# Folding the keys of sixteen latent-attention heads into query weights, and spreading late routing weights by DMA, in a two-layer decoder kernel

### What is the reference?

```python
def _L0_ffn_ref(h, gate_w, gu_w, dp_w, sh_gate_w, sh_up_w, sh_down_w, sh_gate1_w):
    logits = x @ gate_w.T                               # 64 experts
    topv, topi = jax.lax.top_k(logits, 8)
    rw = softmax(topv)
    W = zeros((N, 64)).at[arange(N)[:, None], topi].set(rw)      # routing weights
    gu = einsum('nh,eih->nei', x, gu_w)
    gate, up = gu[..., :64], gu[..., 64:]
    inter_w = silu(gate) * up * W[:, :, None]
    out = einsum('nei,ehi->nh', inter_w, dp_w)
    ...                                                 # plus one shared expert with a sigmoid gate

def _L1_xattn_ref(hidden_q, kv_c, Wq, w_kc_q, w_kc_kv, W_qr, W_kr, Wo):   # 16 heads
    q_hk = (hidden_q @ Wq.T).reshape(b, s, H, K)
    q_big = einsum('bshk,hkq->bshq', q_hk, w_kc_q)
    kv_rope = kv_c * cos + rotate_half(kv_c) * sin      # 64 keys of 64 channels for each sequence
    q_r = einsum('bshq,hqr->bhsr', q_big, W_qr)
    k_r = einsum('bld,hdr->bhlr', kv_rope, W_kr)
    attn = softmax(einsum('bhsr,bhlr->bhsl', q_r, k_r))
    ctx_c = einsum('bhsl,bld->bhsd', attn, kv_rope)
    out = einsum('bhsd,hkd->bhsk', ctx_c, w_kc_kv).reshape(b, s, H * K) @ Wo.T

x = x + _L0_attn_ref(layernorm(x));  x = x + _L0_xattn_ref(layernorm(x), ctx, ctx)
x = x + _L0_ffn_ref(layernorm(x));   x = x + _L1_attn_ref(layernorm(x))
x = x + _L1_xattn_ref(layernorm(x), ctx);  x = x + _L1_ffn_ref(layernorm(x))
```

### Which lines change?

Four things are changed together.

- The routing weights (f32, 64 experts and the shared gate) are transposed, copied to `rows32`, stored to DRAM, and for pairs 14 to 32 loaded back by 19 DMAs, each of which lays two rows over 2 x 64 partitions (128 KB). VectorE multiplies with these in SBUF; the TensorE matmuls that did it for those pairs are gone.
- `A_w` is kept with its channels on the partitions that hold one head of a pair, so that its fold takes two matmuls of 256 columns for each pair of heads in place of four of 128. Before the attention that uses them, eight steps (`folded_keys`) multiply it with the rotated context of all four sequences, and ScalarE copies the result, 16 pieces of 128x512, to `AK` in the expert weights' region. The steps run at five places from the end of the expert loop to the start of the latent attention, in the place of many of the matmuls on zeros.
- The latent scores are then one product of the normalised input with `AK`; the query matmuls, their four copies and the block-diagonal keys are gone. Scores, probabilities and contexts are ordered by half tiles.
- Four of the 36 pieces of rounding go from the place before the latent scores to places behind them.

```diff
@@ -44,10 +44,14 @@
 FFN_PAIR = 18
+SPREAD_FROM, SPREAD_AT, SPREAD_EACH = 14, 15, 4
+KEY_SLOT = STEP_SLOT + FCHUNKS
+KEY_BANKS = ((4, 5), (2, 3), (4, 5), (2, 3), (4, 5), (4, 5), (4, 5), (6, 7))
+KEY_STEPS = dict(last=1, xT=4, probs=5, y=6, q_xT=7, q=8)
...
 IN_FIRST = 2 * DC * FFN // WCOLS
-ROUND = dict(xT=10, v=(14, 14), probs=16, y=18, q_xT=26, probs1=32, stats0=33, norm0=35, add=36)
+ROUND = dict(xT=10, v=(14, 14), probs=16, y=18, q_xT=22, probs1=28, stats0=31, norm0=34, add=36)
@@ -64,11 +68,11 @@
 WARM = dict(xT=2, qkv=10, probs=(6, 2, 2, 1, 4), y=6, yT=5, cross=3, qT=3, xy=1, xprobs=3, xout=28, route=2, rt=2, lg=6, gu=5)
-WARM1 = dict(xT=24, qkv=2, scores=2, probs=(4, 4, 3, 0), yT=7, out=3, q_xT=20, q=3, lprobs=(2, 2, 0, 0), m_xT=20, ffn=5)
+WARM1 = dict(xT=12, qkv=2, scores=0, probs=(0, 0, 0, 0), yT=0, out=3, q_xT=4, q=0, lprobs=(2, 2, 0, 0), m_xT=20, ffn=5)
...
 L1_LOAD = 10
-LATENT_AT = (9, 12, 19, 22)
+LATENT_AT = (9, 12, 19)
...
@@ -217,7 +221,7 @@
         wdq = wsum[:, 8:11]
-        A_w = sb("A_w", [P, DC, 1024])
+        A_w = sb("A_w", [P, 8, D])
@@ -252,6 +256,8 @@
         kvd = [r.rearrange("p (k b n) -> p k b n", k=2, b=2) for r in per_tile("kvd", 512)]
+        ctxT = kvd[0][:, 0].rearrange("p b n -> p (b n)")
+        AK = wreg[:, WCOLS * KEY_SLOT:WCOLS * KEY_SLOT + DC * 4 * 1024].rearrange("p (c s n) -> p c s n", c=DC, s=4)
@@ -266,6 +272,11 @@
         hid.append(E[0])
+        spread = [(r, at) for r, lo, hi in ((kq[1], 0, 4), (PT_flat[0], 0, 4), (PT_flat[1], 0, 4), (E[0], 1, 4), (E[1], 1, 4)) for at in range(lo, hi)]
+        spread = [r[:, TOK * at:TOK * at + TOK] for r, at in spread]
+        spread += [opT[u][:, 2 * k:2 * k + 2].rearrange("p c q -> p (c q)") for u in TILE for k in range(2)]
+        rows32 = sb("rows32", [P, TOK])
+        rw_dram = nc.dram_tensor("rw_rows_dram", (NE, TOK), F32, kind="Internal").ap()
@@ -347,6 +358,16 @@
                     sp.dma_start(ffn_raw[c], ffn_w[:, c]).then_inc(ffn_loaded[c], 16)
+                if p == SPREAD_AT - 1:
+                    sp.wait_ge(S.rw_rows, 1)
+                    sp.dma_start(rw_dram[0:EXPERTS + 1], rows32[0:EXPERTS + 1]).then_inc(S.rw_stored, 16)
+                    sp.dma_start(rw_dram[EXPERTS + 1:NE], rows32[EXPERTS:EXPERTS + 1]).then_inc(S.rw_stored, 16)
+                if SPREAD_AT <= p:
+                    if p == SPREAD_AT:
+                        sp.wait_ge(S.rw_stored, 16 * 2)
+                    first = SPREAD_FROM + SPREAD_EACH * (p - SPREAD_AT)
+                    for q in range(first, min(first + SPREAD_EACH, PAIRS)):
+                        sp.dma_start(spread[q - SPREAD_FROM], rw_dram[2 * q:2 * q + 2].unsqueeze(1).broadcast_to([2, 64, TOK])).then_inc(S.rw_loaded, 16)
@@ -410,9 +431,7 @@
                     for j in range(2):
-                        for c in range(DC):
-                            last = pe.matmul(PS[:, bank, P * c + 64 * j:P * c + 64 * j + 64], staged["wq"][:, 2 * m + j, P * c:P * c + P],
-                                             fold_t[m][:, 64 * j:64 * j + 64], start=True, stop=True)
+                        last = pe.matmul(PS[64 * j:64 * j + 64, bank, 0:D], fold_t[m][:, 64 * j:64 * j + 64], staged["wq"][:, 2 * m + j], start=True, stop=True)
@@ -619,14 +638,7 @@
                     pe.wait_ge(S.h32, p - 1)
-                if p < EXPERTS // 2:
-                    last = pe.matmul(ps_rw[s], pick[p // 16][:, P * (p % 16):P * (p % 16) + P], rwT[:], start=True, stop=True)
-                else:
-                    for u in TILE:
-                        for k in range(2):
-                            last = pe.matmul(ps_rw[s][:, P * u:P * u + P], rwt[u][:, 2 * EXPERTS + k:2 * EXPERTS + k + 1].broadcast_to([P, P]), ident_h[:],
-                                             start=(k == 0), stop=(k == 1))
+                last = pe.matmul(ps_rw[s], pick[p // 16][:, P * (p % 16):P * (p % 16) + P], rwT[:], start=True, stop=True)
@@ -641,6 +653,25 @@
+            keyed = [0]
+            def folded_keys(to):
+                while keyed[0] < KEY_STEPS[to]:
+                    n = keyed[0]
+                    keyed[0] += 1
+                    if n == 0:
+                        pe.wait_ge(S.l_keys, 1)
+                    before = [k for k in range(n) if KEY_BANKS[k] == KEY_BANKS[n]]
+                    if before:
+                        pe.wait_ge(S.l_ak, 2 * before[-1] + 2)
+                    elif KEY_BANKS[n] != (6, 7):
+                        pe.wait_ge(S.h32, PAIRS - 1)
+                    for i in range(2):
+                        for j in range(2):
+                            last = pe.matmul(PS[:, KEY_BANKS[n][j], D * i:D * i + D], A_w[64 * j:64 * j + 64, 2 * (n // 2) + i, P * (n % 2):P * (n % 2) + P],
+                                             ctxT[64 * j:64 * j + 64], start=True, stop=True)
+                    last.then_inc(S.l_ak_ps, 1)
@@ -650,25 +681,31 @@
             pe.wait_ge(S.m_rwT, TILES)
-            pe.wait_ge(S.picks, 16 * TILES)
+            pe.wait_ge(S.picks, 16)
...
                     expert_in(p + 2)
-                if p + 2 < PAIRS:
+                if p + 2 < SPREAD_FROM:
                     routing_in(p + 2)
+                if p == PAIRS - 1:
+                    folded_keys("last")
...
-            pe.wait_ge(S.l1_loaded, 16 * 4)
-            keep_warm(WARM1["xT"], 5)
-            for u in TILE:
+                    for u in TILE:
+                        pe.transpose(PS[0:EXPERTS + 1, 2, TOK + P * u:TOK + P * u + P], E[u][:, 128:128 + EXPERTS + 1], ident).then_inc(S.l_kvT_ps, 1)
+            folded_keys("xT")
+            keep_warm(WARM1["xT"], 0)
+            for u in TILE:
+                if u:
+                    pe.wait_ge(S.l_ak, 2 * KEY_STEPS["xT"])
...
@@ -695,62 +733,50 @@
             causal_in(1, 2 * D, 3 * D, S.c_v_ps)
-            keep_warm(WARM1["scores"], 5)
+            keep_warm(WARM1["scores"], 7)
...
             for u, h in HALVES:
-                keep_warm(WARM1["probs"][2 * u + h], 5)
+                if (u, h) == (1, 0):
+                    folded_keys("probs")
+                keep_warm(WARM1["probs"][2 * u + h], 7)
...
             attend(1, 1, vbc, HD + 1)
-            keep_warm(WARM1["yT"], 5)
+            folded_keys("y")
+            keep_warm(WARM1["yT"], 1)
...
             for u in TILE:
-                keep_warm(WARM1["out"], 5)
+                keep_warm(WARM1["out"], 7)
...
-            keep_warm(WARM1["q_xT"], 5)
+            folded_keys("q_xT")
+            folded_keys("q")
+            keep_warm(WARM1["q_xT"], 2)
...
                 transposes(psW[u], chunks(xn[u], 2)).then_inc(S.x_qT_ps, 1)
-            def latent_queries(u, h):
+            def latent_scores(u, r):
                 pe.wait_ge(S.x_qT, TILES + u + 1)
-                for m in range(4 * h, 4 * h + 4):
-                    for c in range(DC):
-                        last = pe.matmul(psW[u][:, P * m:P * m + P], A_w[:, c, P * m:P * m + P], opT[u][:, c], start=(c == 0), stop=(c == DC - 1))
-                last.then_inc(S.l_q_ps, 1)
-            def latent_scores(u, h):
-                pe.wait_ge(S.l_keys, u + 1)
-                pe.wait_ge(S.l_q, count(0, u, h))
-                for m in range(4 * h, 4 * h + 4):
+                pe.wait_ge(S.l_ak, len(KEY_BANKS) * (r + 1))
+                for c in range(DC):
                     for b in range(2):
-                        last = pe.matmul(psW[u][64 * b:64 * b + 64, P * m:P * m + P], kq[u][:, P * m + 64 * b:P * m + 64 * b + 64], kvd[u][:, 0, b], start=True, stop=True)
+                        last = pe.matmul(psW[u][64 * b:64 * b + 64, 512 * r:512 * r + 512], opT[u][:, c, 64 * b:64 * b + 64],
+                                         AK[:, c, 2 * u + b, 512 * r:512 * r + 512], start=(c == 0), stop=(c == DC - 1))
...
-            keep_warm(WARM1["q"], 5)
-            for h in range(2):
-                latent_queries(0, h)
-            for h in range(2):
-                latent_scores(0, h)
-                latent_queries(1, h)
-            for h in range(2):
-                latent_scores(1, h)
-            def latent_probs_T(u):
-                for h in range(2):
-                    keep_warm(WARM1["lprobs"][2 * u + h], 5)
-                    probs_T(u, h, S.l_p, count(0, u, h), S.l_pt_ps)
-            def latent_context(u):
+            def latent_probs_T(u, h):
+                keep_warm(WARM1["lprobs"][2 * u + h], 7)
+                probs_T(u, h, S.l_p, count(0, u, h), S.l_pt_ps)
+            def latent_context(u, h):
                 pe.wait_ge(S.l_vals, u + 1)
-                for h in range(2):
-                    pe.wait_ge(S.l_pt, count(0, u, h))
-                    for b in range(2):
-                        last = pe.matmul(psW[u].rearrange("p (m q) -> p m q", q=P)[:, 4 * h:4 * h + 4, 64 * b:64 * b + 64], kvd[u][:, 1, b],
-                                         PT[u][:, 4 * h:4 * h + 4, 64 * b:64 * b + 64], start=True, stop=True)
```

(119 more changed lines are left out.)

### What did one profiled run look like?

How to read it: one execution, slowest core, us unless ns; L and a number is a source line. 1 busy time by engine, 2 the same in 40 slices (tenths; PEclk the granted TensorE clock), 3 DMA queues, 4 the chain that set the end, 5 groups by cost and what they waited for, 6 DMA issues and landing times.

```text
span 219.3 us, 4959 instructions; the slowest of 8 cores (217.7 to 219.3 us)
## 1 busy us (share of the span) xinstructions
PE 197.7 (90%) x1869; PEld 151.4 (69%) x1869; DVE 171.1 (78%) x401; ACT 124.8 (57%) x298; POOL 62.1 (28%) x90
## 2 busy tenths in 40 slices
PE   0179999999899997999999999999898999999993
PEld 0135779885358474988888888886455759878781
DVE  2599739897857779969888789866888678798884
ACT  2566385444576165888887887644259212355472
POOL 4107069001051301435444343442131010352100
PEclk9999999999999999999999999999999999999999
DMA  6999799982004803998999970000000000000001
GB/s 145 193 199 197 162 279 288 319 300 79 0 0 124 214 4 79 269 305 259 294 325 290 321 208 36 1 3 0 0 0 0 3 0 4 0 3 0 0 3 48
DMA packets 14392, 27.15 MB, mean 124 GB/s; under 512 B 2528, under 2 KB 7456, under 8 KB 13856
## 3 DMA queue, kind: packets, MB, share of 16 engines
q1 hardware_dynamic: 14080, 25.78, 42.1%
q10 hardware_dynamic: 288, 1.05, 1.7%
HBM read 26.56 MB, written 0.26 MB: 122 GB/s over the span
## 4 chain that ended last, share of the span: by engine, by line
PE 61%; DVE 20%; ACT 5%; issue 4%; DMA 4%; POOL 3%; SPq 1%; POOLq 0%; DVEq 0%; ACTq 0%
PE PS L614 18%; PE PS L640 9%; PE PS L364 4%; DMA wreg<-l0w_dram 4%; PE PS L377 4%; PE PS L721 3%; PE PS L407 3%; PE PS L414 2%; PE PS L676 2%; PE PS L490 2%; PE PS L480 2%; PE PS L729 2%; PE PS L400 2%; PE PS L517 2%; DVE E L1252 2%
## 5 line engine op out<-in xcount | busy, mean ns | idle before, releaser
L614 PE MATMUL PS<-xT_hi,wreg 128*128 128x256 f16 x264 | 48.3, 273 | 0.0
L1206 POOL TENSOR_TENSOR hid<-hid 128x256 f16<-128x256 f32 x33 | 28.2, 856 | 46.6 <-ACT hid L811 46.6
L614 PE MATMUL PS<-xT_lo,wreg 128*128 128x256 f16 x132 | 36.0, 273 | 0.0
L1261 DVE SCALAR_TENSOR_TENSOR wreg<-stage,wreg 128x768 f16<-128x768 f32 x33 | 31.1, 949 | 0.0
L377 PE MATMUL PS<-zeros 128*128 128x512 bf16 x97 | 29.5, 393 | 0.0
L640 PE MATMUL PS<-wreg,hid 128*128 128x256 f16 x198 | 27.2, 273 | 0.9 <-ACT hid L811 0.5
L614 PEld LDWEIGHTS PS<-xT_hi,wreg 128*128 128x128 f16 x264 | 25.8, 98 | 3.1 <-issue 0.2
L811 ACT ACTIVATE wreg<-stage 128x768 f16<-128x768 f32 x33 | 27.3, 836 | 0.1
L811 ACT ACTIVATE hid<-hid 128x256 f16<-128x256 f32 (+1 forms) x41 | 16.2, 395 | 12.3 <-DVE hid L1548 11.4
L1543 DVE SCALAR_TENSOR_TENSOR hid<-PS,hid 128x256 f32<-128x256 f32 x33 | 13.9, 422 | 10.5 <-ACT hid L1020 10.3
L640 PEld LDWEIGHTS PS<-wreg,hid 128*128 128x128 f16 x198 | 19.0, 98 | 4.1 <-POOL hid L1206 1.0
(11 more groups left out here) (219 smaller groups left out, 399.7 us busy)
## 6 DMA issues: line engine op xcount, KB each, us to landing
stage<-experts_dram SPq DMA_DIRECT2D x33, 384.0 KB, 5.8
wreg<-ffn_w_dram SPq DMA_DIRECT2D x6, 384.0 KB, 6.0
wreg<-wq_dram SPq DMA_DIRECT2D x2, 1024.0 KB, 9.8
wreg<-woT_dram SPq DMA_DIRECT2D x2, 1024.0 KB, 15.9
wreg<-l0w_dram SPq DMA_DIRECT2D x4, 256.0 KB, 7.5
wreg<-wkcqT_dram SPq DMA_DIRECT2D x8, 128.0 KB, 4.6
kq<-picks_dram ACTq DMA_DIRECT2D x2, 512.0 KB, 5.5
wreg<-wqrT_dram SPq DMA_DIRECT2D x4, 192.0 KB, 6.5
```

The source lines that it names most:

```text
L614: last = pe.matmul(ps_gu[s][:, TOK * h:TOK * h + TOK], w16[:, w + off:w + off + P], xT[:, c], start=(k == 0), stop=(k == 5))
L1206: pool.tensor_tensor(b_lo[p % 2], b_h[p % 2], b_hi[p % 2], ALU.subtract).then_inc(S.h_lo, 1)
L1261: dve.scalar_tensor_tensor(w16[:, w + WCOLS:w + 2 * WCOLS], stage[:, p % STAGES], WSCALE, w16[:, w:w + WCOLS], ALU.mult, ALU.subtract).the ...
```

### How fast was the old version?

| | us |
|---|---|
| median of 3 runs | 221.75 (221.42 to 222.07) |
| the profiled execution | 221.14 |
| its span, first to last instruction, slowest core | 219.3 |
| spans of the other cores | 217.7 to 219.2 |
| TensorE busy | 197.7 (90%) |
| VectorE busy | 171.1 (78%) |
| ScalarE busy | 124.8 (57%) |
| GpSimd busy | 62.1 (28%) |

### What did the forecast say?

TensorE was taken to bound the kernel in the fold, the expert loop and the latent attention's first half. The terms -2.2 + 0.8 - 0.9 + 1.0 - 2.3 = -3.6 gave 218.2 us, range 215.4 to 221.2.

### What happened to the run time?

Run time went up by 25.2%.

| | before | after |
|---|---|---|
| median, us | 221.58 | 277.38 |
| ratio, 95% interval | | 1.252 (1.248 to 1.256) |
| span of the profiled execution, slowest core, us | 219.3 | 275.7 |
| spans of all cores, us | 217.7 to 219.3 | 268.7 to 275.7 |

The account below looks back on a forecast made before the run.

Parts of the forecast that it names:

- The loop's matmuls: Expert loop: dropping the routing matmul, worth 0.10 us, from 18 pairs and four small matmuls from the last gives about -2.2 us.
- The DMA: Expert loop: 19 loads equal 6.3 more expert loads, the queue awaits the store; weights come late once, +0.8 us.
- The strongest counter-case: Expert loop: blocked queue and 19 loads starve weights some 4 us, VectorE stalls at pair 14; 222.6 us; chance of slower 0.14.
- The fold: Fold of `A_w`: half the matmuls should halve a 1.03 us step; two steps precede the first attention's probabilities, -0.9 us.
- The hand-over to causal attention: Before and within causal attention: ScalarE gets sixteen copies of about 0.60 us, eight ahead, two between exponentials; +1.0 us.
- The latent attention: Latent attention, first half: first reduction, held by the scores, starts 2.5 us sooner; roundings put behind return 0.2; -2.3 us.

### Why was the prediction wrong?

A gain of 3.6 us was forecast, 218.2 us; the kernel took 277.4. The main cause is the form of the 19 loads that lay the routing weights on the partitions. Each reads 2 rows, repeated 64 times, and with 2 as the outermost dimension it runs on two of the sixteen DMA engines: where it ran alone, the DMA engines were busy at a share of 0.13 (2/16 = 0.125) and moved 46 GB/s, with exactly two packets under way in 86% of the time. With the same loads taken from a plain tensor of 128 rows the kernel took 228.6 us, so 48.8 of the 55.8 us are the form. With 128 distinct rows ordered 2 x 64 it took 278.0, so it is not the repeated reading; and with each load split into two, of one row over 64 partitions, it took 239.6, though the same rows were read as often.

The Trainium skill has this rule: its page "DMA: Bandwidth & Descriptors", section "Why a DMA increments its semaphore by 16 and not by 1", says that a DMA takes the largest number of engines, up to 16, that divides the slowest dimension other than 1 of both access patterns, and its "Rules for kernel authors" warn of a small outermost dimension. By that rule these loads get two engines, and this case's traces agree, with the share of 0.13 and 0.14 in the two slow kernels.

Point by point:

- **The loop's matmuls, -2.2 us: right in size.** A pair fell from 2.07 to 1.97 us once the loads were in.
- **The DMA, +0.8 us: this step failed.** It priced the 19 loads by their bytes, as 6.3 expert loads more at the rate of the others. What was measured is about 2.5 us of queue time for each 128 KB once the queue was full, 44.2 us for the 19 loads, in the same queue as the expert weights. VectorE waited 9.4, 11.1 and 11.4 us for weights and then 24.9 us for the last of the loads; these four waits are 56.9 us.
- **The strongest counter-case that the prediction named** had the right mechanism: the blocked queue, starved weights and the wait at pair 14. It was given some 4 us, less than a tenth of what it cost, because the loads were taken at the rate of the others; and its 222.6 us do not follow from the terms, as 4 in place of 0.8 gives 221.4. Even with the loads in the plain form the rest of that price was there: the store to DRAM and the wait for it cost 4.4 us (228.6 against 224.2). Without it the kernel still took 224.2, 1.2 more than with no loads at all (223.0), though the matmuls were gone; this last difference is at the edge of the two intervals (1.007 to 1.014 and 1.000 to 1.008 times before). The new loads fill DMA engines that the weights already kept busy: from 96 to 130 us an expert load landed 8.8 us after its issue, 5.5 before.
- **The fold, -0.9 us: nearly right.** A step fell from 1.03 to 0.58 us, and the loop's first pair on the chain of waits began at 86.96 in place of 87.62 us, so -0.7.
- **The hand-over to causal attention, +1.0 us: too small.** From the loop's result to the latent attention's input it is 22.7 us before and 24.5 after, +1.8, with ten of the sixteen copies of the keys in that stretch.
- **The latent attention, -2.3 us: the gain was there and was given back.** The first reduction came 2.6 us sooner behind the latent attention's input (7.1 us after it, 9.7 before), at the end of the last rounding ahead of it, as forecast. But from the reduction to the second tile's addition it took 21.6 us, 20.6 before. The step gave 0.2 us for that, and it was 1.0: four roundings had only moved to the other side of the first reduction, on the same engine, which was busy for 19.3 of these 21.6 us, and for 17.9 of the 20.6 before. With the hand-over the stretch behind the loop came out at 67.2 us, 67.0 before.
- **TensorE's clock stood in no term.** With the fold, the new order and the moved roundings, but without the loads, 8 of 40 cores in five executions had a mean clock of 0.990 or 0.991 and took 219.9 to 221.4 us (mean 220.8); the other 32 had 0.997 or more and took 216.9 to 219.7 us (mean 218.4). In seven executions of the kernel before all 56 cores had 0.997 or more (mean 218.8 us). As the slowest core sets the time, the lower clock takes back what the other cores gained, and the one execution without such a core took 221.05 us. In the profiled execution the clock of the two cores concerned was about 0.6 in the first 4 us of the expert loop; why it fell stays open.
- So the fold by itself brought nothing that the metric shows: with the fold, the new order and the moved roundings, but without the loads, the kernel took 223.0 us, 1.004 (1.000 to 1.008) times before, where -1.3 - 0.9 had been forecast for these parts. On the cores that kept their clock the mean gain was 0.4 us.

### What carries over to other kernels?

Before a new DMA is priced by its bytes, look at the outermost dimension of both its patterns: a broadcast that puts a 2 there made a load of 128 KB hold its queue for about 2.5 us in place of 0.45 to 0.77 in the plain form. A DMA put into the queue of a paced weight stream is paid for by its issue, by any wait ahead of it, and, as far as the runs can tell, by the bytes where the engines were busy already; here a tenth of a microsecond of TensorE per pair could not pay for that. And work moved behind a stage on the same engine is still to be done there: count it where it lands.

### What did the runs show of the hardware that was not expected?

The issue of a DMA often took 0.43 to 0.50 us, and mostly 2.4 to 4.0 us behind loads that ran on two engines: the loads' slowness comes back as time of the issuing queue, and an expert's weights got out only every 13 us. It is a matter of degree: in the kernel before, eight expert loads in a row took 13.26 us, 1.66 each.

TensorE's clock fell at the start of the expert loop on some cores. With the fold but without the loads, core 1 had 0.64 from 86 to 90 us and core 7 had 1.00 (columns: busy time of TensorE, its weight loads, VectorE, ScalarE and GpSimd, then clock, DMA share, GB/s):

```profile
82.00:86.00 4.00, 2.78 (x23) 1.73 (x22) 3.97 (x14) 2.27 (x7) 0.10 (x1) 1.00 0.28 59
86.00:90.00 4.00, 3.67 (x21) 2.53 (x20) 3.48 (x7) 2.63 (x6) 2.42 (x3) 0.64 1.02 234
```

```profile
82.00:86.00 4.00, 2.46 (x18) 1.19 (x16) 3.93 (x8) 2.70 (x7) 0.86 (x1) 1.00 0.71 187
86.00:90.00 4.00, 4.00 (x39) 3.61 (x38) 3.87 (x8) 3.47 (x9) 2.30 (x3) 1.00 0.92 168
```

TensorE had been busy 2.78 and 2.46 of the 4 us before, so the idle time there does not tell the two apart; core 0, where the clock fell to 0.59, had been busy for 2.45 us, as long as core 7. The cores with the drop were the slowest, with 219.9 and 221.1 us against 216.9 to 219.5; why it takes some cores and not others, and none in the kernel before, stays open.
